# Chunked gated delta rule with an MLP behind it: batches of four chunks in place of groups of eight, and the rows of the triangles split by parity

### What does this kernel compute?

```python
# q, k, v: x @ W, causal depthwise convolution over 4 tokens, silu; q and k divided by their L2 norm
beta = sigmoid(x @ Wb) * 2.0
g = -exp(A_log) * softplus(x @ Wa + dt_bias)
alpha = exp(g)

def step(state, inp):                                   # one token, all heads
    q_t, k_t, v_t, a_t, b_t = inp
    retained = einsum('bhvk,bhk->bhv', state, k_t)
    rk = retained[..., None] * k_t[:, :, None, :]
    vk = v_t[..., None] * k_t[:, :, None, :]
    state = a4 * (state - b4 * rk) + b4 * vk
    o_t = einsum('bhvk,bhk->bhv', state, q_t)
    return (state, o_t)

_, outT = scan(step, state0, (qT, kT, vT, aT, bT))      # 2048 tokens
out = out * rsqrt(mean(out * out) + EPS_RMS) * o_norm_w * silu(x @ Wg)
x = layernorm(x + out @ Wo)
x = layernorm(x + mlp(x))                               # mlp: 256 -> 512 -> 512 -> 128, relu between
```

### What was edited?

The order of work is set by batches (two tiles, four chunks) where it was set by groups (four tiles). The first batch's nine projection steps come with four steps of the second batch among them; the second batch's other five steps, the third batch's and the relations of tiles 2 and 3 stand behind the first batch's relations. Eight inversions of two tiles replace four inversions of four tiles. The 32x32 blocks of a batch are 64; each is placed on two partitions, u and u + 64: `unit` has the whole block on both, `xinv` has 16 of its 32 rows on each, the even rows on the first 64 partitions and the odd rows on the others. A step of the inversion works on (i + 1) // 2 rows where it worked on i. `START` goes from -134 to -82, `SLOTS` from 7 to 5, and the fills among the last chunks begin 8 chunks before the end, not 12 (80 of them, not 120; the 24 in the tail stay). Small changes to semaphore counts are left out of the diff below.

```diff
--- before.py
+++ after.py
@@ -51,11 +51,12 @@
 NEG = -1e30
 W_SCALE = 64.0
 WEIGHTS_AHEAD = 4
-INV = 1 + 2 * (B - 2)
+INV = 4 + 2 * (B - 2)
 PARTS = ((0, 0), (0, 1), (1, 0))
-SLOTS = 7
+SLOTS = 5
 PHASE = 15.0
-START = -134.0
+START = -82.0
+SPREAD = 4.61
 FILL_CHUNK = (0.3, 0.6, 1.5, 4.3, 4.6, 5.2, 10.5, 11.5, 12.5, 13.5)
 FILL_TAIL = 24
 HEADS = (0, 4, 1, 5, 2, 6, 3, 7)
@@ -116,20 +117,27 @@
 
         return lambda pos: t + span * pos / NSTEP
 
-    def relate(t, s, j):
-
+    def relate(t, tile):
+
+        s, j = tile // TPG, tile % TPG
         put(t, "decay", s, j)
         put(t + 4.0, "scores", s, 2 * j)
         put(t + 5.0, "scores", s, 2 * j + 1)
 
-    def invert(t, s, span):
+    def invert(t, b, span):
 
         for i in range(1, B - 1):
-            put(t + span * (i - 1) / (B - 2), "invert", s, i)
-        put(t + span, "blocks", s, 0)
-
-    def cross(t, s, j):
-
+            put(t + span * (i - 1) / (B - 2), "invert", b, i)
+        put(t + span, "blocks", b, 0)
+
+    def blocks_in(t, b):
+
+        for n in range(TPB):
+            put(t + 0.1 * n, "block", (TPB * b + n) // TPG, (TPB * b + n) % TPG)
+
+    def cross(t, tile):
+
+        s, j = tile // TPG, tile % TPG
         put(t, "turn", s, j)
         put(t + 1.2, "cross1", s, j)
         put(t + 3.2, "cross2", s, j)
@@ -139,73 +147,72 @@
         for name, at in FINISH:
             put(t + at * scale, name, s, j)
 
-    for p in range(NSTEP // 2):
-        for b in range(2):
-            for k in range(2):
-                t = START + 3.4 * (4 * p + 2 * b + k)
-                put(t, "begin", b, 2 * p + k)
-                put(t + 1.6, "proj", b, 2 * p + k)
-            put(t + 6.5, "norm2", b, p)
+    def step(t, b, pos, span):
+
+        put(t, "begin", b, pos)
+        put(t + span / 2, "proj", b, pos)
+        if pos < NSTEP - 1 and pos % 2:
+            put(t + span + 3.3, "norm2", b, pos // 2)
+
+    t, behind = START, 0
+    for pos in range(NSTEP):
+        step(t, 0, pos, 3.0)
+        t += 3.0
+        if pos % 4 == 3:
+            for n in range(2):
+                step(t, 1, behind, 2.0)
+                behind += 1
+                t += 2.0
+    for pos in range(behind, NSTEP):
+        step(t, 1, pos, 3.2)
+        t += 3.2
+    put(START + 37.0, "cum", 0, 0)
     for b in range(2):
-        put(START + 54.4 + 3.2 * b, "begin", b, NSTEP - 1)
-        put(START + 56.0 + 3.2 * b, "proj", b, NSTEP - 1)
-        put(START + 60.4 + 3.0 * b, "logs", b, 0)
-        put(START + 63.4 + 3.0 * b, "cneg", b, 0)
-        put(START + 72.0 + 4.0 * b, "vals", b, 0)
-    put(START + 60.0, "cum", 0, 0)
-    for j in range(TPG):
-        relate(START + 65.0 + 3.5 * j, 0, j)
-    put(START + 84.0, "units", 0, 0)
-    project(2, steady(START + 61.5, 40.0))
-    invert(START + 92.0, 0, 26.0)
-    for j in range(TPG):
-        put(START + 119.0 + 0.1 * j, "block", 0, j)
+        put(START + 39.5 + 19.5 * b, "logs", b, 0)
+        put(START + 42.5 + 19.5 * b, "cneg", b, 0)
+        put(START + 52.0 + 14.0 * b, "vals", b, 0)
+    for n in range(TPB):
+        relate(START + 40.0 + 4.0 * n, n)
+        relate(START + 66.0 + 5.0 * n, TPB + n)
+    put(START + 52.0, "units", 0, 0)
+    invert(START + 55.0, 0, 18.0)
+    blocks_in(START + 76.0, 0)
     for hh in range(2):
-        put(START + 104.0 + 3 * hh, "keys", 0, hh)
+        put(START + 56.0 + 3 * hh, "keys", 0, hh)
     for k, name in enumerate(("read", "readq", "gpq")):
-        put(START + 108.0 + 1.5 * k, name, 0, 0)
-    cross(START + 125.0, 0, 0)
-    project(3, lambda pos: START + 102.0 + 4.0 * pos if pos < 6 else -9.0 + 18.0 * (pos - 6))
-
-    for s in range(groups):
-        more = s + 1 < groups
-        for c in range(CPG):
-            t = PHASE * (CPG * s + c)
-            j, odd = c // 2, c % 2
-            for name, ahead, at in CHUNK:
-                g = CPG * s + c + ahead
-                if g < CPG * groups:
-                    put(t + at, name, g // CPG, g % CPG)
-            if j + 1 < TPG:
-                put(t + 6.0, "keys", s, 2 * j + 2 + odd)
-            elif more:
-                put(t + 6.0, "keys", s + 1, odd)
-            if c + 1 < TPG:
-                cross(t + 9.0, s, c + 1)
-            if c % CPB == 0:
-                put(t + 3.0, "gate", 2 * s + c // CPB, 0)
-            if c % 2 and (more or c + 1 < CPG):
-                finish(t + PHASE, s, j)
-        t = PHASE * CPG * s
-        if more:
-            relate(t + PHASE * 1 + 4, s + 1, 0)
-            relate(t + PHASE * 2 + 1, s + 1, 1)
-            relate(t + PHASE * 3 + 3.5, s + 1, 2)
-            relate(t + PHASE * 3 + 7.5, s + 1, 3)
-            put(t + PHASE * 3 + 15, "units", s + 1, 0)
-            invert(t + PHASE * 4 + 9, s + 1, 33.0)
-            for j in range(TPG - 1):
-                put(t + PHASE * 7 + 1 + 0.1 * j, "block", s + 1, j)
-            cross(t + PHASE * 7 + 9, s + 1, 0)
-            put(t + PHASE * 8 - 0.1, "block", s + 1, TPG - 1)
-            put(t + PHASE * 3 + 11, "vals", 2 * s + 2, 0)
-            put(t + PHASE * 7 + 4, "vals", 2 * s + 3, 0)
-    for b in range(4, batches):
-        project(b, steady(PHASE * (4 * b - 13), PHASE * 4))
+        put(START + 60.0 + 1.5 * k, name, 0, 0)
+    cross(START + 78.0, 0)
+    project(2, lambda pos: START + 56.0 + 3.2 * pos if pos < 8 else 7.0 * (pos - 8))
+
+    for c in range(CPG * groups):
+        t = PHASE * c
+        tile, odd = c // 2, c % 2
+        for name, ahead, at in CHUNK:
+            if c + ahead < CPG * groups:
+                put(t + at, name, (c + ahead) // CPG, (c + ahead) % CPG)
+        if c + 2 < CPG * groups:
+            put(t + 6.0, "keys", (c + 2) // CPG, (c + 2) % CPG)
+        if c % CPB == 0:
+            put(t + 3.0, "gate", c // CPB, 0)
+            cross(t + 9.0, tile + 1)
+        if odd and c + 1 < CPG * groups:
+            finish(t + PHASE, tile // TPG, tile % TPG)
+    for b in range(1, batches):
+        t = PHASE * CPB * b
+        if b >= 2:
+            for n in range(TPB):
+                relate(t - 70.0 + 6.0 * n, TPB * b + n)
+            put(t - 50.0, "vals", b, 0)
+        put(t - 57.0, "units", b, 0)
+        invert(t - 52.0, b, 37.0)
+        blocks_in(t - 11.0, b)
+        cross(t - 6.0, TPB * b)
+    for b in range(3, batches):
+        project(b, steady(4.0 + PHASE * SPREAD * (b - 3), PHASE * SPREAD))
     end = PHASE * CPG * groups
     finish(end + 2, groups - 1, TPG - 1)
     n = 0
-    for c in range(CPB * batches - 12, CPB * batches):
+    for c in range(CPB * batches - 8, CPB * batches):
         for at in FILL_CHUNK:
             put(PHASE * c + at, "fill", n, 0)
             n += 1
@@ -235,14 +242,16 @@
     steps = order(NG)
     on_pe = program(steps, "pe")
 
-    ring_use, proj_use, pair_use, logs_before = {}, {}, {}, {}
+    ring_use, proj_use, pair_use, logs_before, pairs_before = {}, {}, {}, {}, {}
     for st in on_pe:
         name, s, i = st
         if name == "proj":
             proj_use[s, i] = len(proj_use)
         elif name == "norm2":
             pair_use[s, i] = len(pair_use)
-            logs_before[s, i] = s if s >= 2 else 0
+            logs_before[s, i] = len(pairs_before)
+        elif name == "logs":
+            pairs_before[s] = len(pair_use)
         if name in ("gate", "vals", "decay", "scores", "cross1", "cross2", "keys", "turn_o", "mix", "split",
                     "up", "mid", "down"):
             ring_use[st] = len(ring_use)
@@ -307,6 +316,7 @@
         nmat = sb("nmat", [P, TPG, H, C])
         amat = sb("amat", [P, SLOTS, H, C])
         unit = sb("unit", [P, B, B])
+        xinv = sb("xinv", [P, B // 2, B])
         prod = sb("prod", [P, BT])
         umat = sb("umat", [P, TPG, H, C])
         t11 = sb("t11", [P, H, B])
@@ -360,7 +370,7 @@
         lnp = amat[:, 2, :, :].rearrange("p h t -> p (h t)")[:, 0:2 * NT * H]
         w0_raw = amat[:, 3, :, :].rearrange("p h t -> p (h t)").bitcast(F16).rearrange("p (a f) -> p a f", a=2)
 
-        scratch = nc.dram_tensor("scratch", (2, 2, P, B * B), F32, kind="Internal").ap()
+        scratch = nc.dram_tensor("scratch", (2, 2, P // 2, B * B), F32, kind="Internal").ap()
 
 
         ld_x = [sem(f"ld_x{q}") for q in range(4)]
...
@@ -484,41 +494,66 @@
             sp.dma_start(k1_raw, k1.rearrange("(a p) f -> p a f", p=P)).then_inc(ld_mlp, 16)
             sp.dma_start(k2_raw, k2.rearrange("(a p) f -> p a f", p=P)).then_inc(ld_mlp, 16)
 
+            def parity(ap, q):
+
+                return ap.rearrange("u (k r t) -> u k r t", r=2, t=B)[:, :, q, :]
+
             def to_units(s, j):
 
+                b = (TPG * s + j) // TPB
                 sp.wait_ge(scores_done, 2 * (TPG * s + j) + 2)
-                for b in range(4):
-                    u = (4 * j + b) * H
-                    sp.dma_start(scratch[0, s % 2, u:u + H, :].rearrange("h (i t) -> i h t", t=B),
-                                 nmat[b * B:(b + 1) * B, j, :, b % 2 * B:(b % 2 + 1) * B]).then_inc(unit_out, 16)
```

(110 more changed lines are left out.)

### What does the profiler show before the change?

The page is one execution under the profiler, slowest core; times in us unless marked ns, Lnnn a source line. Parts: engine busy times, 40 slices in busy tenths (PEclk is TensorE's granted clock), DMA queues, the critical chain, the costliest instruction groups (busy, mean ns, idle before and its releaser), DMA issues.

```text
span 666.0 us, 21542 instructions
## 1 busy us (share of the span) xinstructions
PE 598.7 (90%) x9350; PEld 510.1 (77%) x9350; DVE 348.7 (52%) x885; ACT 305.8 (46%) x533; POOL 151.3 (23%) x169
## 2 busy tenths in 40 slices
PE   4669999996999998999999997999989799999997
PEld 3558877885787887878788886787778587788886
DVE  0784504494254669644445687435447956435442
ACT  3343258331246644664566545555544225345343
POOL 1055735232222221113213220141221001001000
PEclk8699999998697999899899998998989979999999
DMA  5820001102000110210000102100001020000000
GB/s 176 224 65 1 3 1 18 49 2 57 10 14 10 21 39 10 52 24 2 19 11 14 45 10 44 31 2 19 10 10 49 10 57 19 10 2 10 10 10 6
DMA packets 49039, 19.58 MB, mean 29 GB/s; under 512 B 38064, under 2 KB 45488, under 8 KB 48944
## 3 DMA queue, kind: packets, MB, share of 16 engines
q1 hardware_dynamic: 48944, 18.20, 11.6%
HBM read 12.94 MB, written 5.24 MB: 27 GB/s over the span
## 4 chain that ended last, share of the span: by engine, by line
PE 66%; DVE 16%; issue 9%; ACT 3%; DMA 3%; POOL 2%; SPq 2%; DVEq 0%; POOLq 0%
PE bank L1185 18%; PE bank L1210 8%; PE bank L1375 5%; PE recur_ps L1323 5%; DVE prod L977 4%; PE bank L1220 4%; DVE unit L980 3%; PE bank L1255 3%; PE recur_ps L1311 2%; PE bank L1282 2%; PE bank L1246 2%; PE bank L1256 2%; PE recur_ps L1333 2%; PE recur_ps L1292 2%; PE recur_ps L1300 2%
## 5 line engine op out<-in xcount | busy, mean ns | idle before, releaser
L1185 PE MATMUL bank<-x,w_taps 128*128 128x256 f16 x1728 | 219.0, 282 | 9.0 <-DVE w_taps L892 5.9
L1185 PEld LDWEIGHTS bank<-x,w_taps 128*128 128x128 f16 x1728 | 165.9, 100 | 42.5 <-issue 11.1
L608 POOL TENSOR_TENSOR sq<-kq 128x512 f32<-128x512 f32 x64 | 69.0, 1078 | 284.5 <-ACT kq L707 267.0
L707 ACT ACTIVATE kq<-bank 128x512 f32<-128x512 f32 x64 | 38.2, 597 | 78.6 <-PE bank L1185 78.4
L1210 PE MATMUL bank<-x,w_taps 128*128 128x256 f16 x576 | 73.9, 275 | 0.0
L1210 PEld LDWEIGHTS bank<-x,w_taps 128*128 128x128 f16 x576 | 52.8, 98 | 7.8
L980 DVE TENSOR_TENSOR unit<-unit,prod 128x30 f32<-128x30 f32 (+14 forms) x120 | 46.6, 389 | 4.1
L999 DVE TENSOR_TENSOR keyd<-bank,dend 128x512 f32<-128x512 f32 x32 | 22.1, 690 | 44.0 <-PE bank L1282 43.8
L977 DVE TENSOR_TENSOR prod<-unit 128x30 f32<-128x30 f32 (+14 forms) x120 | 42.6, 355 | 2.1
L638 POOL TENSOR_TENSOR state_g<-state,decay_end 128x256 f32<-128x256 f32 x32 | 20.4, 637 | 101.6 <-DVE state L1028 101.6
L1100 DVE SCALAR_TENSOR_TENSOR h<-bank,h 128x512 f16<-128x512 f32 x32 | 22.0, 687 | 38.8 <-ACT h L801 33.4
(11 more groups left out here) (150 smaller groups left out, 943.3 us busy)
## 6 DMA issues: line engine op xcount, KB each, us to landing
kq<-in_L_attn_conv_k SPq DMA_DIRECT2D x8, 256.0 KB, 8.7
kq<-in_L_attn_conv_q SPq DMA_DIRECT2D x8, 256.0 KB, 9.2
scratch<-nmat SPq DMA_DIRECT2D x64, 32.0 KB, 1.7
unit<-scratch SPq DMA_DIRECT2D x4, 512.0 KB, 3.4
scratch<-unit SPq DMA_DIRECT2D x16, 128.0 KB, 2.2
umat<-scratch SPq DMA_DIRECT2D x64, 32.0 KB, 2.0
nmat<-in_L_attn_x SPq DMA_DIRECT2D x4, 256.0 KB, 3.5
xres<-in_L_attn_x SPq DMA_DIRECT2D x16, 64.0 KB, 1.9
```

The source lines that it names most:

```text
L608: nc.gpsimd.tensor_tensor(sq[:, pos % 2, :].rearrange("p (n t) -> p n t", t=2 * C), src, src, ALU.mult).then_inc(sq_done, 1)
L707: nc.scalar.activation(batch_of(b, HEADS[pos]), ps, ACT.Silu, scale=1 / W_SCALE).then_inc(silu_done, 1)
L1185: last = mm(proj_bank[proj_use[b, pos] % 2][:, slot * BT:(slot + 1) * BT], w_taps[:, 2 * pos + slot, w_part, j, :], x16[:, x_part, b * BT ...
```

### What were the times without the change?

| | before |
|---|---|
| time, median of 3 runs | 670.68 us (670.58 to 674.09) |
| the profiled execution: its time | 667.77 us |
| its span in the profile | 666.0 us |
| mean granted TensorE clock | 0.944 of full speed |
| TensorE matmuls busy | 598.7 us, 90% of the span |
| VectorE busy | 348.7 us, 52% |
| ScalarE busy | 305.8 us, 46% |
| GpSimd busy | 151.3 us, 23% |
| projection matmuls (L1185, L1210) | 2304 of 9350 |
| two multiplications and additions of the inversion (L977, L980) | 120 + 120 instructions, 42.6 + 46.6 us |
| update of the state (L1028), 32 times | first at 173.8 us, last at 640.5 us |

### What did the forecast say?

It took a prologue until 171.9 us, then 32 chunks of about 15 us with TensorE busy 88 to 97%; about 25 us saved in the prologue, 4 charged in the loop, net 21 off 670.7: 650 us, between 638 and 662.

### Faster or slower?

Slower: a run takes 2.8% more time than it did.

| | before | after |
|---|---|---|
| time, median of 4 runs | 670.63 us | 690.08 us (685.75 to 692.95) |
| ratio, 95% interval | | 1.0279 (1.0202 to 1.0356) |
| the profiled execution: time, span | 667.77, 666.0 us | 687.78, 686.0 us |
| first state update (VectorE) | 173.8 us | 155.6 us |
| last state update | 640.5 us | 660.8 us |

The account below looks back on a forecast made before the run.

Parts of the forecast that it names:

- The prologue would be about 25 us shorter: Prologue, before the first state matmuls: fewer projection steps and tiles and a shorter inversion, less extra transfers, spare about 25 us.
- 23 had been worked out for fewer projections and relations: Prologue, before the load of the triangles: five steps fewer with norms spare 15 us, two tiles fewer some 8.
- The forecast had the inversion 4 to 5 us shorter: Prologue's inversion on VectorE: halving the rows spares 4 to 5 of its 29 us.
- Seven inversions in the loop would cost 4 us: Loop: inversions run in seven stretches, not three, and TensorE idles more during them; charged 4 us in all.
- The four loads were charged 1 or 2 us: Prologue: the extra loads and stores in 128-byte pieces cost 1 or 2 us.
- 17 us of VectorE work for each inversion: Loop: each of the seven inversion stretches has about 17 us of VectorE work.
- TensorE's load in the loop hardly moves: Loop: later projection steps replace forty fills, so TensorE's load per chunk hardly moves.
- The strongest way to the other side, 679 us: Loop: recurrence queues behind inversions in 17 chunks, 2 us each (34 us), or batches arrive late: 679 us; slower given 0.07.
- The rival, VectorE's work alone: Loop, theory B of the follow-ups: VectorE's extra inversion work, 51 us more, stretches the loop; no chance given.

### Why was the prediction wrong?

The forecast was 650 us, from 638 to 662, with a chance of 0.88 for faster; the kernel took 690.1 us where it had taken 670.6, a ratio of 1.0279 (1.0202 to 1.0356).

**The main cause.** In the loop (from the first state update to the last) VectorE runs its instructions in a fixed order, and the new order puts the first instruction of each inversion but the loop's first 5.8 units behind the last relation of its batch (its last instruction on the triangular matrices that the inversion starts from), where it had been 10.3 (a chunk is 15 units). Between the two the blocks go out to DRAM in four stores and come back, now in four loads: 11 us in the stretch looked at (565.6 to 576.3 us). So VectorE stood idle six times in the loop, 5.3 to 6.9 us each, 36.3 us in all (0.8 us before), with ready work of the recurrence behind the wait; TensorE then idled 2.8 to 6.3 us each time, 26.7 us in all, and in the stretch looked at came back at half clock (0.50 granted from 578.5 to 582 us). The loop's first inversion, placed 12.8 units behind its relation, had no wait. With those waits taken away and the same count of transfers kept (from the second batch on they went into a spare buffer, the two larger ones at half their bytes, and the inversion worked on the first batch's blocks), the kernel took 646.4 us; with the transfers gone too, 643.5 us. All of the new VectorE work was still there, and the loop was 463.8 and 465.4 us, like the 466.7 us of before, where the changed kernel needs 505.2. Of the 39.8 us between 505.2 and 465.4, 27.7 are idle time of TensorE and 12.1 the same matmuls at a lower clock. The rest of the diff, with its other order of projections and its fewer buffers and fills, therefore costs the loop nothing that shows. The Trainium skill, in "DMA: Bandwidth & Descriptors", section "Rules for kernel authors", says to issue a transfer early, compute, and wait on its semaphore late; the traces agree, with 6.4 us lost where the wait came early and 0.3 us where it came late.

**The prologue would be about 25 us shorter.** Right in kind, over by 7 us: the first state matmuls came 17.4 us earlier (171.9 to 154.5) and the first state update 18.3 us earlier. In two variants that run the same prologue it came at 153.9 and 152.6 us, not 155.6, so up to 3 us of the 7 may be this one execution's. The chain that ended last, in the kernel after:

```profile
102.91 4.63 DMA unit<-scratch
...
136.58 3.96 DMA scratch<-xinv
...
154.49 1.01 PE recur_ps L1368 x16
```

The last load of the blocks came 21.5 us earlier (124.4 to 102.9), where 23 had been worked out for fewer projections and relations. From there to the store of inverted blocks on this chain it took 33.7 us, where it had been 32.1 (156.5 - 124.4). The forecast had the inversion 4 to 5 us shorter. This first inversion's own instructions came to 3.0 us less (20.8 us against 23.9), but keys, norms and the relations of tiles 2 and 3 now stand between them, so that from its first instruction to its last it took 27.0 us instead of 28.8. Beside that the load lands 1.4 us later, and that store starts 1.9 us later behind the inversion's end: on SyncE's queue the stores of the inverses stand behind four stores of the new relations. From the store to the state matmuls it took 17.9 us instead of 15.4, with the store on the chain at 3.96 us instead of 1.93.

**Seven inversions in the loop would cost 4 us.** This is the step that failed: the loop grew by 38.5 us. The charge was made from one stretch of the kernel before in which TensorE idled 4.7 us during an inversion, against 1.4 without. That stretch held no wait for the blocks: the old order left 8.3 us between relation and inversion, with nine instructions of the recurrence and the tail in them, and the blocks landed 0.31 us after VectorE had come to the inversion. The diff moved that distance, and the forecast counted instructions and did not look at what stood between the relation and the inversion. The four loads were charged 1 or 2 us, once, in the prologue; what showed in place of 4 us is 39.8 us, the loop's length with the six waits less its length without them.

**17 us of VectorE work for each inversion.** Right: 17.1 us. A chain of narrow instructions does not halve with its elements: the whole falls to 0.77.

**TensorE's load in the loop hardly moves.** Right: 432.6 us busy before, 435.5 and 431.2 us in the two runs without waits. The 447.5 us of the changed kernel are the same matmuls at a lower clock, 0.93 granted against 0.95 before and 0.96 to 0.97 without waits. The Trainium skill, in "TensorE: Matmul & The Clock Gate", section "What's actually happening", has two states of that clock, 1.2 GHz after idling and 2.4 GHz when busy; the 0.50 granted behind the 6.3 us gap agrees.

**The strongest way to the other side, 679 us.** It named both mechanisms, the recurrence queueing behind inversion steps in 17 chunks, or blocks late over DRAM. The second, with the wait at the load and not at the return, was the main one; it was given 0.07.

**The rival, VectorE's work alone.** It is not the cause by itself, since the loop is back at 464 to 465 us with all of that work in place. But it has a price beside that of the waits. With every second step of the loop's inversions left out, and 37.0 us of waits still there, the loop was 484.7 us and the kernel took 666.1. TensorE's gaps behind the loads were as long as in the changed kernel (27.9 us against 27.1), so it is not that a less busy VectorE makes up for them; its wait for the tail's gating (VectorE's last work on a finished tile's output before TensorE transposes it) had gone, from 7.7 us to 0.6. With the inversions started later and packed closer, the waits fell to 8.1 us, but the tail's gating queued behind inversion steps, TensorE waited 18.5 us for it, and the kernel took 673.3 us; the same packing without any loads took 665.2 us where the unpacked order took 643.5. With the parity split undone the kernel took 690.8 us: waits of 18.1 us in place of 36.3, 29.9 us more VectorE work, and a wait for the gating of 22.0 us. So VectorE's inversion work costs where the gating queues among it, and the loads where VectorE stands for them. Whether the two prices add up is not shown: no run left out both the waits and the extra work.

### What carries over to other kernels?

When a round trip over DRAM feeds an engine that runs in a fixed order, the distance in that order between producer and consumer has to cover the whole trip, measured from the instruction that makes the last of the data, over the stores, to the last load's landing (565.6 to 576.3 us here); and a batch half as long also leaves half the time (here 60 units, not 120) in which relations, trip and inversion have to fit. More distance is not free either: bought by packing the inversion it cost 15.1 us. Before pricing the instructions that a diff adds, subtract the two positions in the old and the new order and set them against that trip. And to test such a wait, keep the transfer and take the waiting away, by landing it in a spare buffer: that parts the wait from the traffic in one run.

### What did the runs show of the hardware?

A batch's 64 blocks in two transfers of 256 KB, and two of 128 KB in 128-byte pieces, took 4.4 and 3.6 us from issue to landing (medians of the kernel after), 6.6 us from the first issue to the last landing in the stretch shown; one transfer of 256 KB with the parity split undone took 3.5 us, and one of 512 KB in the kernel before 3.4. So twice the bytes in one transfer cost nothing, and four transfers in a row, two of them in small pieces, took 3 us more than one; how much of that is the count and how much the pieces, no run parts. The Trainium skill, in "DMA: Bandwidth & Descriptors", section "Rules for kernel authors", advises one transfer over all 128 partitions in place of two over their halves; the 6.6 us for four against 3.4 for one agree in kind, though no run here loads just the two halves. On VectorE, a multiplication of 240 elements took 402 ns and one of 120 elements 274 ns: halving the elements spared a third.

Some of VectorE's inversion instructions took far longer than others of their size, and GpSimd was at work each time. VectorE and then GpSimd in one such stretch of the kernel after:

```profile
116.27 0.29 DVE L1022 TENSOR_TENSOR xinv<-xinv,prod 128x126 f32<-128x126 f32 x1
116.59 1.00 DVE L1019 TENSOR_TENSOR prod<-xinv,unit 128x119 f32<-128x119 f32 x1
```

```profile
116.37 1.09 POOL L643 TENSOR_TENSOR sq<-kq 128x512 f32<-128x512 f32 x1 [13.00 <-ACT kq L742]
```

Of the 480 two-operand instructions of the inversions, 36 started while a GpSimd instruction ran, and 33 of these took over 0.5 us, up to 1.11; none of the other 444 did. In the kernel before it was 18 of 19, and none of 221.
